# The last causal attention, query-major softmax replaced by a key-major form in two score passes

### What does this kernel compute?

```python
def _L3_attn_ref(x, Wq, bq, Wk, bk, Wv, bv):
    q = jnp.einsum('btc,dc->btd', x, Wq) + bq
    k = jnp.einsum('btc,dc->btd', x, Wk) + bk
    v = jnp.einsum('btc,dc->btd', x, Wv) + bv
    scale = x.shape[-1] ** (-0.5)
    scores = jnp.einsum('btd,bsd->bts', q, k) * scale
    causal = jnp.tril(jnp.ones((Tn, Tn), dtype=bool))
    scores = jnp.where(causal, scores, -jnp.inf)
    attn = jax.nn.softmax(scores, axis=-1)
    return jnp.einsum('bts,bsd->btd', attn, v)
...
h = h + _L3_attn_ref(_layernorm(h, axis=-1), L3_attn_Wq, L3_attn_bq, ...)
h = h + _L3_ffn_ref(_layernorm(h, axis=-1), L3_ffn_Wg, L3_ffn_bg, ...)
```

### What was edited?

The last attention is computed with keys on the partitions. A first pass forms the scores by query block (pieces of up to 512 keys), with the causal mask added by a bf16 matmul, and VectorE takes only the row maxima from it. Their negatives, split into a bf16 part and a bf16 rest, are transposed into rows. A second pass forms the scores again, 128 keys by up to 384 queries, in 18 key steps: a bf16 matmul of ones with the shift rows, the mask where needed, and the f32 scores accumulate in one bank, and ScalarE's exponential goes straight into the value matmul. The denominators come from a matmul of ones with the exponentials, 32 output partitions wide. Outputs and denominators are copied, transposed back to tokens, divided and added to the residual once for each chunk of 384 queries. In all of this the two batches use two halves of the array (64 rows, or 64 output columns; the denominators use quarters of 32 columns). The core of the diff, without removed lines that stand in the listing above:

```diff
+SCORE_PIECES = [(i, at, min(512, (i + 1) * P - at)) for i in range(KB) for at in range(0, (i + 1) * P, 512)]
+EARLY_PIECES = sum(1 for i, _, _ in SCORE_PIECES if i < 2 * BC)
+KEY_STEPS = [(c, j) for c in range(NCH) for j in range(BC * (c + 1))]
...
+        def hidden_bank3(n, b):
+            return ps[:, 2 * (n % 2) + b, :]
...
+        def sums_channels(c):
+            return G[:, 1, 2 + c % 2, :]
+        def piece_bank(n, b):
+            return ((0, 1), (2, 3), (6, 7))[n % 3 if n < EARLY_PIECES else 2][b]
+        def key_step(n):
+            c, j = KEY_STEPS[n]
+            skip = max(0, j - BC * c)
+            return c, j, slice(skip * P, CH), slice((BC * c + skip) * P, (c + 1) * CH)
+        def denominators(n):
+            c, j = KEY_STEPS[n]
+            if c == 0 or j == BC * (c + 1) - 1 and j % 2 == 0:
+                return [(n, 0)]
+            return [(n - 1, 0), (n, 1)] if j % 2 else []
+        ones_b = sb("ones_b", [P, P], BF16)
+        ones32 = sb("ones32", [P, 32])
+        causal_b = sb("causal_b", [P, P], BF16)
+        shift_b = sb("shift_b", [P, 2 * BC], BF16)
...
-            pool.wait_ge(mlp_out[3], NCH)
...
-                nc.gpsimd.memset(query3[b][own[1 - b], 0:N], 0.0).then_inc(zeros_ready, 1)
+            pool.wait_ge(mlp_out[3], 1)
+            pool.wait_ge(zeros_ready, 3)
+            nc.gpsimd.memset(flat(Z), 0.0).then_inc(zeros_ready, 1)
...
+            for i, (to, bias) in enumerate(((NF[:, :], w("bq3")), (SA[:, 1, :], w("bk3")))):
+                for c in range(NCH):
+                    act.wait_ge(qk3_ready, i * NCH + c + 1)
+                    nc.scalar.activation(to[:, c * CH:(c + 1) * CH], ps[:, (3 + i * NCH + c) % 8, 0:CH], ACT.Identity,
+                                         bias=bias, scale=1.0).then_inc(qk3_used, 1)
+            def shift_rows(c):
+                act.wait_ge(shift3_turned, c + 1)
+                nc.scalar.activation(gate_b[:, c * CH:(c + 1) * CH], ps[:, (4, 5, 6)[c], 0:CH], ACT.Copy).then_inc(shift3_copied, 1)
+            def expo(n):
+                c, j, at, _ = key_step(n)
+                act.wait_ge(st3_ready, n + 1)
+                if n >= STEPS_HELD:
+                    act.wait_ge(o3_step, n - STEPS_HELD + 1)
+                    act.wait_ge(den3_step, sum(len(denominators(m)) for m in range(n)) - 3)
                 for b in range(B):
-                    nc.scalar.activation(query3[b][own[b], c * CH:(c + 1) * CH], ps[own[b], 3 + c, 0:CH], ACT.Identity,
...
-            for c in range(NCH):
...
+                    nc.scalar.activation(held_hidden(n, b)[:, at], hidden_bank3(n, b)[:, at], ACT.Exp, scale=SCALE).then_inc(p3_ready, 1)
+            def attended_copies(c):
+                act.wait_ge(o3_step, sum(1 for x, _ in KEY_STEPS if x <= c))
+                if c >= 2:
+                    act.wait_ge(o3_turned, c - 1)
+                nc.scalar.activation(out_channels(c), ps[:, 4, 0:CH], ACT.Copy).then_inc(o3_copied, 1)
+                act.wait_ge(den3_step, sum(1 for x, _ in KEY_STEPS if x <= c))
+                nc.scalar.activation(sums_channels(c), ps[:, 5, 0:CH], ACT.Copy).then_inc(o3_copied, 1)
+            shift_rows(0)
+            shift_rows(1)
+            for n, (c, j) in enumerate(KEY_STEPS):
+                expo(n)
+                if c and j == 0:
+                    attended_copies(c - 1)
+                if c == 1 and j == BC * 2 - 1:
+                    shift_rows(2)
+                if c == 2 and j == 2 * BC:
+                    squares([0])
+            attended_copies(NCH - 1)
+            squares([1, NCH - 1])
...
+            V.tensor_copy(causal_b[:, :], w("causal")).then_inc(v3_used, 1)
+            best = den3[:, 0:3, :].rearrange("p a q -> p (a q)").rearrange("p (q a) -> p q a", a=3)
+            link(V.memset(best, -BIG))
+            dve.wait_ge(zeros_ready, 4)
+            def shift_rows(c):
+                q = slice(2 * BC * c, 2 * BC * (c + 1))
+                top, rows = st[:, 0, q], Z[:, BC * c:BC * (c + 1), :, :]
+                link(V.tensor_reduce(top, best[:, q, :], AX.X, ALU.max))
+                link(V.tensor_scalar(shift_b[:, :], top, -1.0, None, ALU.mult))
+                V.tensor_copy(rows[:, :, :, 0], shift_b[:, :].rearrange("p (k b) -> p k b", b=B)).then_inc(shift3_ready, 1)
+                V.scalar_tensor_tensor(rows[:, :, :, 1], top.rearrange("p (k b) -> p k b", b=B), -1.0,
+                                       shift_b[:, :].rearrange("p (k b) -> p k b", b=B), ALU.mult, ALU.subtract).then_inc(shift3_ready, 1)
+                dve.wait_ge(shift3_ready, 2 * c + 2)
+            for n, (i, at, wide) in enumerate(SCORE_PIECES):
+                dve.wait_ge(s3_ready, n + 1)
+                for b in range(B):
+                    V.tensor_reduce(best[:, 2 * i + b, at // 512:at // 512 + 1], ps[:, piece_bank(n, b), 0:wide], AX.X, ALU.max).then_inc(s3_largest, 1)
+                if at + wide == (i + 1) * P and i % BC == BC - 1:
+                    dve.wait_ge(s3_largest, 2 * n + 2)
+                    shift_rows(i // BC)
...
+                dve.wait_ge(o3_turned, c + 1)
+                turned_sums = ps[:, 7, 0:CH].rearrange("p (k t b x) -> p k t b x", t=2, b=B, x=32)
+                den, inverse = (st[:, i, 0:2 * BC].rearrange("p (k b) -> p k b", b=B) for i in (9, 12))
+                link(V.tensor_copy(den, turned_sums[:, :, 0, :, 0]))
+                if c:
+                    link(V.tensor_tensor(den, den, turned_sums[:, :, 1, :, 0], ALU.add))
+                link(V.reciprocal(inverse, den))
+                link(V.tensor_tensor(chunk(T2, c).rearrange("p (q d) -> p q d", d=D), ps[:, 6, 0:CH].rearrange("p (q d) -> p q d", d=D),
+                                     bc(st[:, 12, 0:2 * BC], D), ALU.mult))
+                V.tensor_tensor(chunk(H, c), chunk(H, c), chunk(T2, c), ALU.add).then_inc(o3_used, 1)
+                dve.wait_ge(o3_used, c + 1)
 
             layernorm(flat(H), flat(X), 10, arrive=after_attention)
-            link(V.memset(flat(Z), 0.0))
...
-            pe.wait_ge(qk3_used, B * NCH)
+            pe.wait_ge(qk3_used, NCH)
...
+            pe.wait_ge(qk3_used, 2 * NCH)
+            pe.wait_ge(v3_used, NCH + 1)
+            def scores3(n):
+                i, at, wide = SCORE_PIECES[n]
+                if n >= 3:
+                    pe.wait_ge(s3_largest, 2 * (n - 3 if n <= EARLY_PIECES else n - 1) + 2)
+                masked = at + wide == (i + 1) * P
+                for b in range(B):
+                    last = MM(ps[:, piece_bank(n, b), 0:wide], NF[own[b], i * P:(i + 1) * P], SA[own[b], 1, at:at + wide],
+                              start=True, stop=not masked)
+                if masked:
+                    for b in range(B):
+                        last = MM(ps[:, piece_bank(n, b), wide - P:wide], ident_b[:, :], causal_b[:, :], start=False, stop=True)
                 last.then_inc(s3_ready, 1)
 
...
-                pe.wait_ge(v3_used, NCH)
...
+            def turn_shifts(c):
+                pe.wait_ge(shift3_ready, 2 * c + 2)
+                for j in range(BC):
+                    last = nc.tensor.transpose(ps[:, (4, 5, 6)[c], j * P:(j + 1) * P], blk(Z, BC * c + j), ident)
+                last.then_inc(shift3_turned, 1)
+            def keys3(n):
+                c, j, at, q = key_step(n)
+                if j == 0:
+                    pe.wait_ge(shift3_copied, c + 1)
+                if n >= 2:
+                    pe.wait_ge(p3_ready, 2 * n - 2)
+                elif n == 1:
+                    pe.wait_ge(s3_largest, 2 * EARLY_PIECES)
+                else:
+                    pe.wait_ge(s3_largest, 2 * EARLY_PIECES - 2)
+                for b in range(B):
+                    MM(hidden_bank3(n, b)[:, at], ones_b[own[b], :], gate_b[own[b], q], start=True, stop=False)
+                if j >= BC * c:
+                    for b in range(B):
+                        MM(hidden_bank3(n, b)[:, at.start:at.start + P], causal_b[:, :], ident_b[:, :], start=False, stop=False)
+                for b in range(B):
+                    last = MM(hidden_bank3(n, b)[:, at], SA[own[b], 1, j * P:(j + 1) * P], NF[own[b], q], start=False, stop=True)
+                last.then_inc(st3_ready, 1)
+            def values3(n):
+                c, j, at, _ = key_step(n)
+                if j == 0 and c:
+                    pe.wait_ge(o3_copied, 2 * c)
+                pe.wait_ge(p3_ready, 2 * n + 2)
+                for b in range(B):
+                    last = MM(ps[own[b], 4, at], VT[:, j, b, :], held_hidden(n, b)[:, at], start=j == 0, stop=j == BC * (c + 1) - 1)
+                last.then_inc(o3_step, 1)
+                for m, odd in denominators(n):
+                    _, jm, at, _ = key_step(m)
+                    for b in range(B):
+                        r = 64 * odd + 32 * b
+                        last = MM(ps[r:r + 32, 5, at], ones32[:, :], held_hidden(m, b)[:, at], start=jm == odd,
```

(62 more changed lines are left out.)

### What does the profiler show before the change?

One profiled execution on the slowest core, in us unless ns is written; L12 is line 12 of the kernel. 1 busy time (PEld: TensorE's weight loads), 2 busy tenths in 40 slices (PEclk: granted clock), 3 DMA queues, 4 the chain that ended last, 5 costly groups with the idle time before them and its releaser, 6 DMA issues.

```text
span 726.5 us, 7573 instructions
## 1 busy us (share of the span) xinstructions
PE 427.1 (59%) x2428; PEld 248.6 (34%) x2429; DVE 516.1 (71%) x1211; ACT 229.8 (32%) x426; POOL 68.5 (9%) x35
## 2 busy tenths in 40 slices
PE   5892367381203269040357662877528579993997
PEld 2232253140103233020346551544313146783432
DVE  1979969979897689949747999899785626636000
ACT  2001025256401235130026662000045344551654
POOL 0001702100210000020000000444200100000000
PEclk9996656667655569565658997899958767995899
DMA  9700000000000000000000000000000000000001
GB/s 354 299 0 0 1 0 1 1 0 0 1 0 0 0 0 1 1 0 0 1 0 0 0 0 1 0 0 0 2 0 1 0 1 0 1 1 1 0 12 23
DMA packets 6078, 12.80 MB, mean 18 GB/s; under 512 B 2848, under 2 KB 2848, under 8 KB 5664
## 3 DMA queue, kind: packets, MB, share of 16 engines
q1 hardware_dynamic: 6048, 12.44, 4.5%
HBM read 11.84 MB, written 0.59 MB: 17 GB/s over the span
## 4 chain that ended last, share of the span: by engine, by line
DVE 35%; PE 29%; issue 6%; ACT 3%; DVEq 2%; POOL 0%; ACTq 0%; POOLq 0%
DVE SA L1142 4%; DVE SA L1023 4%; PE ps L1660 3%; PE ps L1777 3%; PE ps L1400 3%; DVE gam L808 3%; PE ps L1418 3%; DVE key L806 3%; PE ps L1796 2%; DVE SA L1024 2%; DVE G L1176 2%; PE ps L1378 2%; DVE SA L1026 2%; PE ps L1580 2%; PE ps L1786 1%
## 5 line engine op out<-in xcount | busy, mean ns | idle before, releaser
L1378 PE MATMUL ps<-weights_sb,X 128*128 128x128 f32 x63 | 15.2, 424 | 92.6 <-DVE X L701 92.6
L434 ACT ACTIVATE G<-ps,weights_sb 128x384 f32<-128x384 f32 x96 | 50.2, 577 | 38.5 <-PE ps L1403 30.0
L1660 PE MATMUL ps<-G 128*128 128x360 f32 x128 | 45.5, 501 | 26.6 <-DVE G L1176 13.9
L1636 PE MATMUL ps<-parts,ring 128*128 128x288 bf16 (+1 forms) x384 | 37.7, 252 | 18.8 <-DVE G L1136 17.4
L1400 PE MATMUL ps<-XF,weights_sb 64*128 64x384 f32 x192 | 48.3, 588 | 0.3 <-DVE st L978 0.3
L416 ACT ACTIVATE T<-XC 128x384 f32<-128x384 f32 x27 | 14.1, 522 | 100.9 <-DVE XC L674 100.9
L1580 PE MATMUL ps<-weights_sb,SA 128*128 128x128 f32 x54 | 11.1, 358 | 59.3 <-DVE SA L1026 59.3
L1378 PEld LDWEIGHTS ps<-weights_sb,X 128*128 128x128 f32 x63 | 12.5, 223 | 94.1 <-issue 66.9
L1418 PE MATMUL ps<-G,weights_sb 128*64 128x384 f32 x192 | 42.6, 523 | 1.7 <-ACT G L434 1.7
L384 POOL TENSOR_TENSOR G<-PR,PT 128x720 f32 (+1 forms) x16 | 29.5, 1844 | 113.1 <-DVEq L1169 78.8
L1636 PEld LDWEIGHTS ps<-parts,ring 128*128 128x128 bf16 x384 | 28.1, 102 | 29.6 <-DVE G L1136 20.6
(11 more groups left out here) (391 smaller groups left out, 1035.9 us busy)
## 6 DMA issues: line engine op xcount, KB each, us to landing
gam<-gammaT SPq DMA_DIRECT2D x2, 2048.0 KB, 13.1
G<-edges SPq DMA_DIRECT2D x2, 1024.0 KB, 11.9
weights_sb<-weights SPq DMA_DIRECT2D x1, 1385.0 KB, 15.8
weights_sb<-weights SPq DMA_DIRECT2D x1, 955.5 KB, 13.2
weights_sb<-weights SPq DMA_DIRECT2D x1, 900.0 KB, 12.0
weights_sb<-weights SPq DMA_DIRECT2D x1, 867.0 KB, 12.2
out<-H SPq DMA_DIRECT2D x6, 96.0 KB, 1.8
XF<-xT SPq DMA_DIRECT2D x1, 512.0 KB, 4.2
```

Of the source, the lines that this page charges most:

```text
L434: nc.scalar.activation(held_hidden(n, b), hidden_bank(n, b), func, bias=bias[:, j:j + 1]).then_inc(g_ready[m], 1)
L1378: last = nc.tensor.transpose(ps[:, c, j * P:(j + 1) * P], blk(src, BC * c + j), ident)
L1636: last_mm = MM(ps[:, 2 * s + t, a * NT:b * NT], turned_oh[s][:, (i * GRP + t) * P:(i * GRP + t + 1) * P], parts[:, k, a:b, :].rearrange("p ...
L1660: last_mm = MM(ps[:, 7, 0:FEAT * NT], dst_lo_oh[s][:, t, :], outer[s][:, t, :, :].rearrange("p f t -> p (f t)"), start=False, stop=False, ...
```

### How long did it take before?

| | us |
|---|---|
| median of three runs | 728.39 (725.91 to 728.92) |
| profiled execution, time | 728.28 |
| profiled execution, span | 726.5 |
| busy in the span: TensorE matmul (PE) | 427.1 (59%) |
| TensorE weight load (PEld) | 248.6 (34%) |
| VectorE (DVE) | 516.1 (71%) |
| ScalarE (ACT) | 229.8 (32%) |
| GpSimd (POOL) | 68.5 (9%) |

### Did it help?

Run time stayed within half a per cent, up by 0.46%.

The kernel after the change takes 731.32 us (median of seven runs, 730.17 to 732.03) where the kernel before takes 728.39 (also the median of seven runs): a ratio of 1.0046, 95% interval 1.0031 to 1.0061. It is slower by 2.9 us, nearly half a per cent. The profiled execution took 730.17 us, with a span of 728.4 us.

A forecast was written before the change was run, and what follows sets the result against it. The prediction took TensorE's columns to bound the stage: first phase 11 us, second phase 48 us, tail 4 us, starting the normalisation at 659.5 rather than 655.04, 4.5 us more. It forecast 733 us, range 726 to 740.

The forecast's parts named there:

- The late score pieces: Second phase: score pieces of the maxima pass still to come after the first key step, 3072 columns, 5.3 us.
- Summing TensorE's columns: From the value projection's eviction to the last normalisation, waits are nearly all TensorE, so its columns are priced and added.
- The alternative: Rival in the run without the maxima pass: extra TensorE pieces fill second-phase gaps, so about 722 us; no chance given.
- Start and first phase: Before the first key step: 3200 paired score columns, mostly at the low clock, 11 us, from 596.4 to 607.5.
- The second phase: Key steps, denominators, late score pieces, masks, shift and output transposes, and waits: together 48 us, to 655.5.
- the price of the denominators: Second phase: about nine groups of 384 columns over four array quarters, 1.2 us each, 10.7 us in all.
- A full key step: Second phase: 1.81 us, read from the last expert stage; 18 steps hold 15 full widths, 27.1 us.
- Masks and transposes: Second phase: masks, shift and output transposes on TensorE, 4 us.
- the waits: Second phase: waits at chunk borders, 1 us.
- The tail: After the last value matmul: last sums copied by ScalarE, transposed, inverted and added, 4 us against 0.5 before.
- three outcomes: Whole kernel: chances of faster 0.18, within half a per cent 0.27, slower 0.55.
- The way to a gain: Quarters overlap fully at 0.8 a group, a higher early clock saves 3 us, tail 3 us: about 725 us; faster 0.18.

### Why was the prediction right, and where its sum was off?

**The main cause.** The change is slower because the exact row maxima now cost a scores pass of their own. The key-major form cannot subtract a maximum that it has not yet seen, so it forms all scores once for the maxima, turns these into rows, and forms the scores again. With that pass and its shift rows left out, the kernel took 711.5 us instead of 731.32, and the stage of the attention 43.5 us instead of 63.3, against 60.4 before the change. The key-major form by itself therefore saved 16.9 us (it drops the transposes, their copies and the zero-padded scores; no run parts these), and the maxima pass took 19.8 us back. The difference is the 2.9 us measured. Of the 19.8 us, 11.6 are a first phase in which no exponential can start, and 8.2 lie in the second phase, which took 38.0 us without the pass instead of 46.2. The late score pieces with their masks hold 6.2 us of that phase by the chain. The matmuls that add the shift rows hold 3.6 us of it by the chain, but their removal gave back little: a full step took 1.65 us without them instead of 1.72.

**Summing TensorE's columns**, as the prediction did, was the right method for the second phase. The alternative, that score pieces and shift rows only fill gaps that TensorE has anyway, would have given 722 us without the maxima pass; it was 711.5.

**Start and first phase** were forecast as 596.4 to 607.5, 11 us, with all of TensorE's columns priced at the low clock. It lasted 11.56 us, but for another reason. The clock was low only from about 596.5 to 600; then VectorE's reductions held the chain for 4.79 us, which the prediction had mentioned only as needing "about" as much. With the reductions narrowed to 32 columns the phase shrank to 10.53 us, so the two limits lay 1.0 us apart and a sum by either was close. That the number came out is in part luck.

**The second phase** was forecast as 48 us and took 46.2. The step that failed is the price of the denominators: 1.2 us for each group over four quarters of the array, 10.7 us in all. Measured, a group of four quarters took 0.78 us (642.33, eight instructions), no more than a group of two (610.41, four instructions, 0.77), and together they took 6.9 us on the chain, 3.8 less. Four quarters thus cost as much as two. The Trainium skill, "TensorEngine Tiling (Array Packing)", section "Tiling Modes", says that the array splits into four tiles of 128 rows by 32 columns that run independently. This trace agrees, with 0.78 us for four and 0.77 for two. A full key step was forecast at 1.81 us and took 1.72, but steps of fewer columns cost more than their share, so that the key steps hold 26.2 us of the chain where 27.1 had been forecast. The late score pieces took about what was forecast, 5.5 us without their masks against 5.3, by two errors that cancel: one piece of 512 columns had been counted in both phases, and a paired piece of 512 columns took 1.06 us rather than the 0.89 us that 1.73 ns a column gives. Masks and transposes took 4.3 us for 4. What ran over is the waits: 1 us had been forecast for chunk borders, and the chain holds 3.3 us, nearly all of it ScalarE's (two copies of shift rows 0.99, the load of the exponential's table 1.28, the first exponentials 0.88). Part of that hides the scores of the first two steps. The table load, which the prediction left out, delayed the first value matmul by 0.46 us: with the table loaded early, that matmul followed 0.46 us closer on the first key step.

**The tail**, the copies, transposes and division after the last value matmul, was forecast as 4 us against 0.5 before, and took 3.73. With it left out, the kernel took 727.6 us, as long as before the change. So the tail's extra 3.2 us is as large as the whole loss, and so is the gain of starting the first scores ahead of the values' eviction with the table preloaded (728.4 us). Neither is a second cause beside the maxima pass; each is a serial piece of the same size as the balance.

**The sum.** 1.8 + 11.1 + 48 + 4 = 64.9 us was forecast for the stage against 60.4 before, so 4.5 us slower; 63.3 came out, 2.9 slower. Direction and mechanism held, and the denominators are the term that was too large. Of its three outcomes the prediction gave most to a loss of over half a per cent (0.55); the ratio of 1.0046 lies just inside half a per cent (0.27), and its interval, 1.0031 to 1.0061, holds both. The way to a gain that the prediction named needed three things at once. The quarters did overlap fully, and the clock did rise early, but VectorE's reductions took up what that gave, and the tail was 3.73 us and not 3.

**The halves.** With both batches on one row half the kernel took 766.6 us, 35 us more, so sharing the array is what keeps the change near the kernel before. At full clock it is worth 0.64 us of f32 scores a step. The rest is in part clock. The mean granted clock was 0.764 to 0.773 over some 764 us, against 0.778 to 0.783 over some 729 us after the change; taken as a mix of 0.50 and 1.00, that is some 35 us more at 0.50, which at half speed cost about 17 us. By this estimate about 18 us of the 35 are the halves, where 19 had been expected. Why the clock stayed low is open.

### What carries over to other kernels?

When a softmax is turned so that the exponentials feed the next matmul directly, price the maxima as a whole pass: here 19.8 us against 16.9 saved. Sum the matrix engine's columns by a loop of the same kernel that already runs the new form, and price narrow outputs in four column quarters like those in two (0.78 us against 0.77 here). What a matmul takes on the chain need not be what its removal gives back: the shift matmul took up to 0.27 us a step here, and a step without it was 0.07 us shorter. A change that nearly breaks even can be decided by its serial ends, the wait before the first matmul and the copies, transposes and divisions after the last one, so look there early: here each end was worth about as much as the whole loss.

### What did the runs show of the hardware?

In the kernel after the change TensorE was idle for 1.9 us before the first score (593.28 to 595.15), and the granted clock, 1.00 (2.4 GHz) during the idle stretch, fell to 0.50 (1.2 GHz) only when work had resumed, from 597 to 599. The executions with the maxima narrowed and with the tail left out, which keep the idle stretch, show the same fall (0.50 from 600 to 602 and from 597 to 599). With the idle stretch filled, or cut by the earlier start into pieces of at most about 1.1 us, the clock stayed at 1.00, and the 384-column piece took 0.85 us in place of 1.58. These are single executions, one of each kernel; the time with the stretch filled did not fall.

With both batches in one row half, the clock stood at 0.50 for 60 us while TensorE was never idle. That was a single execution, of 782.87 us, where the median of this kernel was 766.6.

A pair of f32 matmuls of 64 rows and 384 columns took 0.65 us on two row halves and 1.29 us on one, at full clock. Behind a score piece in the same halves the shift matmul took 0.16 us, and behind the values, in column halves, 0.27 us. ScalarE's table load took 1.28 us, and the first exponential began 0.01 us after its end.
